# Audio tower with attention and experts on one core: the order of the attention's emptying, and of the tables behind it

## What was changed

Program order is changed on four engines in the steps B to B+4 and the tiles behind them. On VectorE the experts of group six move from step B+1 to the end of step B and their places ahead of the first sublayer of step B+2; those of the last group move into step B+4; results of a tile are added one tile earlier; the tables follow from tile ALONG on instead of ALONG+2. TensorE's ranking, the last output product, the count and the transposes of the table move with them, and the first tile of the second batch is transposed ahead of the last product of the first. ScalarE copies W1 after the ReLU. Pool scatters all four sequences of group six ahead of the last norm (three before), and `pool.drain()` is new after the store of tile 24. No arithmetic is changed.

```diff
@@ -465,9 +465,9 @@
                     rstd2(t - 4)
             for t in range(B, STEPS):
                 if t == B + 3:
-                    for b in range(done, B - 5):
+                    for b in range(done, B - 4):
                         scatter_rows(b)
-                    done = B - 5
+                    done = B - 4
                 if has(t, 4):
                     rstd2(t - 4)
                 while done < B and scatter_step(done) <= t:
@@ -479,6 +479,8 @@
                 if s < ALONG + 2:
                     pool.wait_ge(f_y, s + 7)
                 scatter_out(s)
+                if s == NT - 14:
+                    pool.drain()
 
 
         @block.scalar
@@ -622,11 +624,6 @@
                 p, even = t // 2, t % 2 == 0
                 if t == 0:
                     xT_copy(1, psO)
-                if t == B - 1:
-                    act.wait_ge(r_eid, 1)
-                    act.wait_ge(l_ffn, 48)
-                    W1_copy(0)
-                    W1_copy(1)
                 if not even and p + 1 < NP:
                     q_copy(p + 1, psB[:, 0, :])
                 if even and p > 0 and p + 3 < NP:
@@ -651,21 +648,24 @@
             xgT_copy(0)
             turned_copy(B - 4)
             act.wait_ge(f_b1T, 1)
+            exponent(B - 1)
+            sums_copy(B - 2)
+            scaled_rows(B - 5)
+            xgT_copy(1)
+            act.wait_ge(r_eid, 1)
+            act.wait_ge(l_ffn, 48)
+            W1_copy(0)
             for t in range(B, STEPS):
                 s = t - B
-                if has(t, 1):
-                    exponent(t - 1)
                 if s > 0:
-                    W1_copy(s + 1)
-                if has(t, 2):
-                    sums_copy(t - 2)
-                if t == B:
-                    scaled_rows(t - 5)
-                xgT_copy(s + 1)
+                    if has(t, 2):
+                        sums_copy(t - 2)
+                    xgT_copy(s + 1)
                 relu(s)
                 if has(t, 3):
                     turned_copy(t - 3)
-                if t > B and has(t, 5):
+                W1_copy(s + 1)
+                if s > 0:
                     scaled_rows(t - 5)
 
             for s in range(ALONG, NT1 - 1):
@@ -956,6 +956,8 @@
                 dve.wait_ge(s_nT, t + 1)
                 dve.tensor_tensor(qm[:, :, :], qT[:, p % 2, :, t % 2 * L:t % 2 * L + L],
                                   psU[:, 0:L].unsqueeze(1).to_broadcast([128, 2, L]), ALU.add).then_inc(s_qm, 1)
+                if t == COUNT + 4:
+                    early_rows()
                 if even and p + 2 < NP:
                     squares1(p + 2)
                 for g in range(NG):
@@ -975,8 +977,6 @@
                     early_tiles()
                 if t == COUNT + 1:
                     early_experts()
-                if t == COUNT + 3:
-                    early_rows()
 
             dve.wait_ge(l_ffn, 48)
             dve.wait_ge(f_b1T, 1)
@@ -988,27 +988,29 @@
                 if has(t, 3):
                     dve.wait_ge(s_P, t - 3)
                     divided(t - 3)
-                if has(t, 3) and has(t, 4):
+                if t == B + 2:
+                    rows_picked(NG - 2)
+                    row_places(NG - 2)
+                if t == B + 3:
+                    dve.wait_ge(s_P, B)
+                if has(t, 4):
                     first_sublayer(t - 4)
-                if s >= 2:
-                    finish_rows(s - 2)
+                if t == B + 4:
+                    experts(NG - 1)
                 ffn_relu(s, e)
                 e_next = tile_expert(s + 1)
-                for g in range(NG):
-                    if ranked(g) == t < STEPS - 1:
-                        places(g)
-                if has(t, 4) and not has(t, 3):
-                    dve.wait_ge(s_P, t - 3)
-                    first_sublayer(t - 4)
-                    ffn_resid(s, e)
-                for g in range(NG - 1):
-                    if ranked(g) - 1 == t:
-                        experts(g)
-                if has(t, 3) or not has(t, 4):
-                    ffn_resid(s, e)
+                if t == B + 2:
+                    expert_seen(NG - 2)
+                if t == B + 4:
+                    expert_seen(NG - 1)
+                    rows_picked(NG - 1)
+                    row_places(NG - 1)
+                ffn_resid(s, e)
+                if s > 0:
+                    finish_rows(s - 1)
+                if t == B:
+                    experts(NG - 2)
                 e = e_next
-            finish_rows(ALONG - 2)
-            experts(NG - 1)
 
             def rest_tiles():
 
@@ -1050,14 +1052,10 @@
                 e = e_next
                 finish_rows(s - 1)
                 if s == ALONG:
-                    expert_seen(NG - 1)
-                    rows_picked(NG - 1)
-                    row_places(NG - 1)
-                if s == ALONG + 2:
                     rest_tiles()
+                if s == ALONG + 1:
+                    rest_rows()
                 if s == ALONG + 3:
-                    rest_rows()
-                if s == ALONG + 4:
                     dve.wait_ge(r_mask, 3)
                     dve.tensor_copy(row0[0:1, NT1:NT], psU[0:1, 64:64 + NT2]).then_inc(r_row, 1)
                     dve.tensor_copy(eid[0:1, NT1:NT], psU[0:1, 32:32 + NT2]).then_inc(r_eid, 1)
@@ -1394,51 +1392,47 @@
                     output(t - 4)
                 if has(t, 2):
                     weigh(t - 2)
+                if t == B + 2:
+                    pe.wait_ge(s_oT, B - 1)
+                    pe.wait_ge(s_OTs, B)
+                    rank_rows(NG - 2)
                 pe.wait_ge(f_xT, s + 1)
                 transpose_rows(s + 1)
+                if t == B + 3:
+                    pe.wait_ge(s_h1, B - 1)
+                    pe.wait_ge(s_on, B)
+                    output(B - 1)
                 ffn_first(s)
-                if has(t, 4) and not has(t, 3):
-                    pe.wait_ge(s_h1, t - 4)
-                    output(t - 4)
-                for g in range(NG):
-                    if ranked(g) == t < STEPS - 1:
-                        pe.wait_ge(s_oT, t - 3)
-                        pe.wait_ge(s_OTs, t - 2)
-                        rank_rows(g)
-                if has(t, 3) and has(t, 2):
-                    pe.wait_ge(s_OTs, t - 1)
+                if has(t, 3):
+                    if t == B + 2:
+                        pe.wait_ge(r_pick, NG - 1)
+                    pe.wait_ge(s_OTs, min(t - 1, B))
                     turn(t - 3)
                 ffn_second(s - 1, e)
-                if has(t, 3) and not has(t, 2):
-                    for g in range(NG):
-                        if B <= ranked(g) <= t:
-                            pe.wait_ge(r_pick, g + 1)
-                    turn(t - 3)
 
             pe.wait_ge(s_h1, B)
             pe.wait_ge(s_oT, B)
+            rank_rows(NG - 1)
             for s in range(ALONG, NT1):
                 pe.wait_ge(f_xT, s + 1)
                 if s < NT1 - 1:
                     transpose_rows(s + 1)
                 ffn_first(s)
-                if s == ALONG + 1:
-                    rank_rows(NG - 1)
-                if s == ALONG + 2:
+                if s == ALONG:
                     pe.wait_ge(r_seen, NG)
                     pe.wait_ge(r_pick, NG)
                     pe.matmul(psU[:, 0:E], ones_bf[0:L, :], seen[0:L, NG, :], start=True, stop=True).then_inc(r_cnt, 1)
-                ffn_second(s - 1, tile_expert(s - 1))
-                if s == ALONG + 4:
+                if s == ALONG + 3:
                     pe.wait_ge(r_pos, NG)
                     pe.wait_ge(r_slots, 6)
                     pe.transpose(psU[0:1, 32:32 + NT2], place[0:NT2, 0:1], ident[0:NT2, 0:NT2]).then_inc(r_mask, 1)
                     pe.wait_ge(r_again, 1)
                     pe.transpose(psU[0:1, 64:64 + NT2], place[0:NT2, 1:2], ident[0:NT2, 0:NT2]).then_inc(r_mask, 1)
                     pe.matmul(psU[:, 128:128 + NT2], ones_bf[0:NT2, :], again[0:NT2, :], start=True, stop=True).then_inc(r_mask, 1)
-            ffn_second(NT1 - 1, tile_expert(NT1 - 1))
+                ffn_second(s - 1, tile_expert(s - 1))
             pe.wait_ge(r_eid, 2)
             transpose_rows(NT1)
+            ffn_second(NT1 - 1, tile_expert(NT1 - 1))
             for s in range(NT1, NT):
                 ffn_tile(s, NT)
             ffn_second(NT - 1, tile_expert(NT - 1))
```

## What the kernel has to compute

```python
h = relu(einsum('blf,of->blo', patches, W) + b)          # 32 x 121 x 128
h = batch_norm(h) * gamma + beta
n = layernorm(h); q, k, v = n @ q_w.T + q_b, ...           # 8 heads of 16
attn = softmax(q @ k.T / 4 + col_bias)                     # col_bias from the last edge into a column
h = h + (attn @ v) @ o_w.T + o_b
n = layernorm(h); e, gate = top_1(n @ Wr + br)             # gate = softmax over one value = 1
h = h + (relu(n @ W1[e] + b1[e]) @ W2[e] + b2[e])          # W1[e] 128x512, W2[e] 512x128
```

## Baseline

| | |
|---|---|
| median of three runs | 260.68 us (260.61 to 261.75) |
| the profiled execution | 260.21 us, span 258.5 us |
| TensorE busy | 232.7 us, 90% of the span |
| VectorE, ScalarE, Pool busy | 180.0, 165.8 and 145.3 us |
| granted clock of TensorE | 0.992 |

### Profiler output for the unedited kernel

How to read it: one execution, slowest core, us unless ns; L and a number is a source line. 1 busy time by engine, 2 the same in 40 slices (tenths; PEclk the granted TensorE clock), 3 DMA queues, 4 the chain that set the end, 5 groups by cost and what they waited for, 6 DMA issues and landing times.

```text
span 258.5 us, 8986 instructions
## 1 busy us (share of the span) xinstructions
PE 232.7 (90%) x2852; PEld 196.4 (76%) x2852; DVE 180.0 (70%) x679; ACT 165.8 (64%) x405; POOL 145.3 (56%) x275
## 2 busy tenths in 40 slices
PE   2999798999999999999999998788987999999960
PEld 2946376778788787887887776577976999999960
DVE  3898456577888878878788988577883665665640
ACT  3964455576867768677785565765644777777720
POOL 8201633345458877787777753366472577764550
PEclk9999999999999999999999999999999999999996
DMA  4100099500001011010111111451134565421000
GB/s 124 52 36 0 17 338 297 172 0 3 3 3 43 22 41 37 27 41 22 41 32 30 39 32 56 123 145 39 41 90 119 153 174 159 130 72 37 26 3 0
DMA packets 14461, 18.20 MB, mean 70 GB/s; under 512 B 3991, under 2 KB 10555, under 8 KB 14416
## 3 DMA queue, kind: packets, MB, share of 16 engines
q1 hardware_dynamic: 10976, 11.23, 15.4%
q0 software_dynamic: 3296, 6.00, 7.8%
q10 hardware_dynamic: 144, 0.41, 0.5%
HBM read 10.58 MB, written 7.54 MB: 70 GB/s over the span
## 4 chain that ended last, share of the span: by engine, by line
PE 68%; DVE 11%; issue 6%; ACT 4%; POOL 3%; DMA 2%; DVEq 1%; POOLq 1%; ACTq 1%; SPq 1%
PE psB L1148 10%; PE psS L1248 9%; PE psS L1164 7%; PE psO L1291 6%; PE psS L1174 5%; PE psO L1238 4%; PE psB L1238 4%; PE psU L1281 3%; PE psO L1269 2%; DVE nmax L944 2%; PE psB L1154 2%; PE psB L1132 2%; PE psU L1275 2%; ACT patT L495 2%; PE psU L1344 2%
## 5 line engine op out<-in xcount | busy, mean ns | idle before, releaser
L442 POOL DMA_INDIRECT out<-y_out,sidx x38 | 37.1, 976 | 24.1 <-DVE y_out L873 15.0
L944 DVE TENSOR_REDUCE nmax<-psS 121x8 f32<-121x968 f32 x32 | 37.2, 1164 | 15.1 <-PE psS L1174 13.8
L435 POOL DMA_INDIRECT region_d<-rows,pos x32 | 34.5, 1079 | 14.5 <-issue 10.6
L607 ACT ACTIVATE PT<-psS 121x968 f32<-121x968 f32 x32 | 31.3, 977 | 17.2 <-DVE nmax L944 14.8
L883 DVE TENSOR_SCALAR hT<-psS,b1T 128x128 f32<-128x128 f32 x76 | 23.4, 346 | 25.9 <-PE psS L1248 24.9
L1248 PE MATMUL psS<-xgT,W_tile 128*128 128x128 f32 x304 | 40.3, 276 | 0.0
L1248 PEld LDWEIGHTS psS<-xgT,W_tile 128*128 128x128 f32 x304 | 37.0, 192 | 0.1
L570 ACT ACTIVATE hT<-psS,b1T 128x128 f32<-128x128 f32 x76 | 23.8, 364 | 15.5 <-PE psS L1248 15.3
L555 ACT ACTIVATE W_tile<-W_sb 128x512 f32 x38 | 23.9, 630 | 6.6 <-issue 4.9
L1238 PE MATMUL psB<-W_sb,hT 128*128 x168 | 22.7, 278 | 2.2 <-DVE y_out L873 1.5
L1164 PE MATMUL psS<-kT,qT 32*121 32x121 f32 x512 | 22.3, 288 | 1.3 <-ACT PT L607 0.7
(11 more groups left out here) (261 smaller groups left out, 537.2 us busy)
## 6 DMA issues: line engine op xcount, KB each, us to landing
xg<-region_d SPq DMA_DIRECT2D x38, 129.0 KB, 2.1
W_sb<-in_L_ffn_W SPq DMA_DIRECT2D x1, 2048.0 KB, 9.9
region_d<-pads SPq DMA_DIRECT2D x1, 1032.0 KB, 6.7
out<-y_out,sidx POOLq DMA_INDIRECT x38, 2.4
b_bc<-in_L_ffn_b SPq DMA_DIRECT2D x1, 512.0 KB, 4.2
region_d<-rows,pos POOLq DMA_INDIRECT x32
xs<-in_x ACTq DMA_DIRECT2D x1, 402.5 KB, 3.6
edge_i<-in_L_attn_edge_index SPq DMA_DIRECT2D x1, 64.0 KB, 3.9
```

The source lines that it names most:

```text
L435: pool.indirect_dma_start(region_d, bass.IndirectOffsetOnAxis(pos[0:L, b:b + 1], 0), rows[0:L, b, E:E + ROW], None, bounds_check=E * CAP - ...
L442: pool.indirect_dma_start(out, bass.IndirectOffsetOnAxis(sidx[:, s:s + 1], 0), y_out[:, u, :], None, bounds_check=N - 1, oob_is_err=False) ...
L607: act.activation(PT[0:L, b % 2, :, :, :], score_half(1), ACT.Exp).then_inc(s_exp, 1)
L944: dve.tensor_reduce(nmax[0:L, :].rearrange("p (j c) -> p j c", c=HB)[:, :, HD + 1:HD + 3], score_half(0), AX.X, ALU.max, negate=True).then ...
```

## A guess before measuring

TensorE was taken to bound the kernel, so only its earlier idle time and the tail could shrink: 260.7 - 2.0 (restart) - 0.5 (emptying) - 1.2 (tail) = 257.0 us, range 253.8 to 260.2.

## Measured

The kernel now needs 0.8% more time.

The changed kernel took 263.32 us (median of 31 runs) against 261.74 us for the kernel before (31 runs beside them): a ratio of 1.008, 95% interval 1.0057 to 1.0104, so about 2 us slower. All ratios here leave out executions more than 1.5% longer than the fastest of their kernel, which is why this one differs a little from what the medians give. Predicted were 257.0 us.

What follows compares the result with a forecast made beforehand.

Steps and rivals of the forecast that it cites:

- What bounds the kernel: TensorE, with hardly a gap from 200 us to the last product; only its idle time before that and the tail can be saved.
- the restart: Start of the second batch, 190 to 200 us, TensorE busy 7.30 of 10 us; 2 us of saving counted.
- The step that failed: Last group's places about 1 us earlier, tables one to two tiles, so second batch's start rows ready 2 to 3 us sooner.
- the emptying: 170 to 175 us, TensorE busy 3.76 of 5 us, waiting for experts, ranks and VectorE's results; 0.5 us of saving counted.
- The fourth scatter: On Pool ahead of the last norm, about 1.05 us, taking back some of the gain at the restart.
- The tail: 6.1 us from Pool's last queue entry to the span's end; the drain was to save 1.2 us, between nothing and 4.
- The strongest way to the other side: Fourth scatter delays last norm 1.05 us, TensorE waits for VectorE, drain only stalls stores: about 262.2 us; chance of slower 0.11.

## Review

### Why the prediction was wrong

It forecast 257.0 us, faster, and the kernel took 263.32, slower by 0.8%. The cause of the measured outcome: in the new order TensorE waits 1.75 us for the copy of tile 0's first weights (W1, copied by ScalarE) and 2.90 us for the last group's experts; behind each wait its granted clock is 0.50, for about 7 and 3 us; TensorE ends 6.7 us later. The drain alone, put into the kernel before, makes it 1.8% faster (257.65 us, the tail behind the last store falls from 6.1 to 1.9 us), and in the changed kernel it hides most of that loss.

- **What bounds the kernel** was right: with the start rows of the second batch 5.4 us later, TensorE ends 6.7 us later, and no slack behind them takes anything back. The other 1.3 us lie at the restart, where the last product of the first batch now stands in TensorE's order behind the transpose that waits for a load (waits of 0.71 and 0.66 us around it). From the start rows to TensorE's end it is 56.1 to 56.3 us in the two kernels with the old order and 57.0 or more in all six with the new one; that move wasn't tried alone.
- **The step that failed: that the places come about 1 us earlier and the start rows 2 to 3 us**, worth 2 us at the restart, with 0.5 us more in the emptying. It counted from the new program order and left out what the moved instructions wait for. The last places came 3.1 us later and the start rows 5.4 us later, so both terms were losses.
- **A part of the change was left out of the sum.** ScalarE's W1 copies moved from the end of the attention to behind four other instructions. With ScalarE's order alone put back, tile 0 came 1.9 us earlier, the first dip of the clock was gone, and the kernel took 258.93 us, 1.0% less than the kernel before. The attention's last maximum comes 0.6 us earlier than before with either order of ScalarE, so the move bought nothing there. The late copy also reaches Pool: counted from one point in the middle of the attention, the last norm came at 85.0 us, with ScalarE's order put back at 81.3, as before the change (81.2), though the fourth scatter still stood ahead of it.
- **The fourth scatter** was priced at 1.05 us of partial give-back. Putting it behind the norm again gave 1.7 us by the ratios and 2.9 us at TensorE's end, since the wait for the experts fell from 2.90 to 1.59 us and behind it the clock stayed at 1.00. The other three scatters stand ahead of the norm as well, and in the new order the norm's sums are ready 4.2 us before Pool gets to it. With none of the four ahead (and ScalarE's order of before) TensorE's wait for the experts was gone and the kernel took 256.92 us, a ratio of 0.981 (0.974 to 0.987), which the times don't tell from the kernel before with the drain alone (0.982).
- **The clock** was in no term, since it was 1.00 throughout in the stretches of before. With products of no use in the two waits it stayed at 1.00, and TensorE ended 3.1 us earlier, though it did more work. The Trainium skill, "TensorE: Matmul & The Clock Gate", section "HAM oscillation — how this bites in real kernels", describes a wait for a DMA after which the next piece of work starts at half clock. The traces agree in part, and here the waits were for other engines: behind the 1.75 us the first product of tile 0 still took 1.13 us and only that of tile 1, 4 us later, took 1.91 at clock 0.50 (1.06 at full clock).
- **The tail was right in kind and mis-sized**: 1.2 us were counted, within nothing to 4, and 4.2 were measured. At the drain Pool stands 5.68 us in the middle of its stores, which it catches up. What the 6.1 us behind the last store consist of (the prediction guessed at Pool closing its queue) no run shows.
- **The strongest way to the other side** (262.2 us) named the fourth scatter, the later norm and TensorE waiting in place, all of which happened; it left out the W1 copies and the clock, and was wrong on the drain. The chance of a slower kernel was put at 0.11 though nothing in the rows spoke against it.

What stays open: the early place of the last group's ranks in TensorE's order, ahead of about 3 us of products that stood in front of them before, wasn't undone alone. With ScalarE's order and the scatter both put back, the ranks started 2 us earlier than before the change, and yet TensorE waited 2.79 us for the experts and ended 2.5 us later than in the kernel before with the drain alone; the times, 0.988 (0.982 to 0.993) and 0.982 (0.973 to 0.991), don't tell these two kernels apart.

### What to carry to other kernels

An instruction that is moved forward in an in-order engine's program gains only if what it waits for comes forward too; follow that chain through the slowest queue (here Pool, with 1.3 us for each scatter) before counting a gain, and price the work that now stands behind the wait. A new wait of TensorE can cost more than itself: behind 1.75 and 2.90 us the work ran at half clock here, behind 1.59 us it didn't. When a change has a part that stands by itself, such as a drain near the end, measure that part alone: here it was worth 4 us, and the rest of the change lost more than that.

### What the runs showed of the hardware

In the kernel before, the span goes on 6.1 us behind the last of Pool's 71 indirect DMAs (32 row scatters, 38 stores and one gather), with no instruction in the profile for that time; in all seven kernels with a drain 13 stores earlier it goes on 1.9 or 2.0 us. Whether the time depends on the number of DMAs wasn't tried. Pool stood 5.68 us idle at the drain in the changed kernel and in the one with the drain alone, of which 0.3 us is the usual pause between two stores.

TensorE's clock fell to 0.50 at about 169 us, after a wait of 1.75 us (0.26 us of work from 166 to 168), and rose again between 175 and 176 us, when TensorE had worked without a pause from 170 on. Behind the wait of 2.90 us it was 0.50 again from 190 to 192 us. In the kernel before, TensorE was busy 3.76 of 5 us from 170 to 175, with a wait of 1.15 us as the longest there, and the clock stayed at 1.00:

```profile
175.13 1.15 PE L1238 MATMUL psB<-W_sb,hT 128*128 x8 [1.15 <-DVE y_out L873]
```

It stayed at 1.00 behind a wait of 1.59 us, too, in the changed kernel with the fourth scatter put back.
